# Second layer norm, router and shared feed-forward in one block, edge batches moved to the expert tiles

## The chip, the cores and the metric

The kernel runs on one core of a Trainium2 chip. Its engines are TensorE (PE, with PEld for the loading of its weights), VectorE (DVE), ScalarE (ACT), GpSimd (POOL) and SyncE (SP), whose queue issues DMAs. They run on their own and wait for each other by semaphores. The metric is the device time of one execution in microseconds, as the median of several.

## The reference, cut to what matters

Four sub-layers are added to `x` (1250 x 512), each on a layer norm of it: a graph network, a feed-forward with experts, a second graph network with attention over edges, and a feed-forward with triangular weights. The change touches the second, and a part of the third that is worked out beside it.

```python
x = x + L0_gnn(layernorm(x), ...)
x = x + L0_ffn(layernorm(x))            # this one
x = x + L1_gnn(layernorm(x), edge_weight, edge_index_t, ...)
x = x + L1_ffn(layernorm(x))

# L0_ffn: y = gelu(x @ Ws1 + bs1) @ Ws2 + bs2, plus two banks of 8 experts, each:
expert = argmax(softmax(x @ Wr + br)); gate = probability of that expert
y += gate * (gelu(x @ W1[expert] + b1[expert]) @ W2[expert] + b2[expert])

# L1_gnn needs, from the edges alone:
exp_e = exp(edge_weight - m);  row_sum = segment_sum(exp_e, src)
# the kernel holds it as a matrix A[dst, src] of summed exp_e, over all 41250 edges
```

`A` depends on edges and weights only, so it can be built at any time before the third sub-layer.

## The kernel before

The nodes are `NT` = 10 tiles of `P` = 128 rows and `NC` = 5 chunks of `CH` = 256 rows. The edges, sorted by destination, are `Q` = 108 groups of 384. Two groups (`PAIR`) make a **batch**, so there are 54.

A batch of `Graph` (`graph`, weighted) is built by two engines. VectorE's `make` writes one-hot rows `hot_src` and `hot_key` from two tables and then, in three weighs, `hot_w[0..2]` (the weight is split in three bf16 parts). TensorE's `multiply(b, s)` is six small bf16 products from `hot_w[s]`, for s = 0, 1, 2, into one PSUM bank per group. VectorE's `add` then adds the two banks to windows of `A`. There is one `hot_src` and one `hot_w[s]`, so a weigh of batch b+1 waits for multiply s of batch b. `sums` interleaves them on VectorE: rows, keys, weigh 0, weigh 1, the first add of the batch before, weigh 2, the second add. The window positions come by `bases`, a register load of up to four values ahead of every one or two batches. `graph.banks` sets in how many PSUM banks batches rotate: two (`PS[0]`, `PS[1]`, later `PS[4:6]`), so that multiply 0 of a batch waits for both adds of the batch before.

The batches stand, in this order: `FIRST_B` = 5, one in each chunk of the router; `SHARED_B` = 2 in each of chunks 1 to 4 of the shared feed-forward; `BANK_B[0]` = 8 alone ahead of the first bank of experts; one in each of 15 of the `ST` = 17 tiles of that bank; `BANK_B[1]` = 3 ahead of the second bank; 15 in its tiles.

The program is a row of blocks with a barrier between them. The order on each engine within a block is that of the code.

- `norm_phase("2", ...)` (L214 to L264) is a block of its own. SyncE issues the loads of router and shared weights and of `W1` (`early`, 8 x 512 KB). GpSimd clears `A` (13 thousand columns). VectorE gets mean and variance (L238), ScalarE the root (L252), VectorE the reciprocal (L240) and then `Xn` tile by tile (L246). TensorE turns each tile (L264) into one of four banks, ScalarE copies it to `XT` (L256).
- The router block (L1207 to L1402). For each chunk four f32 products (L1269) into one bank, `PS[6]`; ScalarE copies the logits (L1309), and the next chunk waits for that. After the fifth the logits are turned (L1276), and VectorE works out softmax, chosen expert (`hotx`), and a place (slot) for each node among the tiles of its expert. For this TensorE counts with two products (L1299, L1300), which stand behind all of `shared(0)`. `slot` (L1383) lets GpSimd scatter `Xn` to `routed` in memory, 20 indirect DMAs (L1255). `shared(c)` on TensorE is eight products up (L1285), then, once ScalarE has the gelu (L1316), four down (L1292); VectorE adds the result to `X` (L1400). Chunks 1 to 4 are a loop.
- The expert block (L1405 and on). For each bank `turn_x(0)`, `up(0)`, `turn_x(1)`, `turn_h(0)`, `up(1)`, then tiles: `turn_x(j + 1)` (L1487), multiply 0, `down(j - 1)` (L1513), multiply 1, `turn_h(j)` (L1506), multiply 2, `up(j + 1)` (L1498). On VectorE a tile is `bias(j)` (L1560) and `sums` of one batch. SyncE loads `xg` from `routed` (L1448) when the tile before is turned, and stores results (L1452); at the start of the block it loads `b1` and `W2` of bank 0, and in the first eight tiles `W1` of bank 1. GpSimd loads `b1` and `W2` of bank 1 over those of bank 0 as each expert is passed. The first load of bank 1 waits until bank 0's results are stored.

## Time and profile before

| | us |
|---|---|
| median of 3 runs (lowest, highest) | 906.92 (904.49, 909.62) |
| the profiled execution | 905.49 |
| its span in the trace | 903.7 |

| engine | busy us | share of the span |
|---|---|---|
| PE | 758.2 | 84% |
| DVE | 523.4 | 58% |
| ACT | 226.2 | 25% |
| POOL | 84.9 | 9% |

Busy time is a mean over stages that differ. The block of the second layer norm starts at 342.8 us of the span, the router at 361.8, the expert block at 458.2, and the one after it at 692.9. A row of the timeline gives the start, the time from the start of the first to the end of the last of its merged instructions, the engine, the line, and in brackets how long the engine was idle before and what ended that.

### The profile page before, as it was taken

The page shows a single profiled execution, that of the slowest core. Times are in us where ns is not written, and L with a number is a line of the kernel's source. Part 1 is how long each engine was busy: PE and PEld are TensorE (multiplying, and loading weights), DVE is VectorE, ACT ScalarE, POOL GpSimd, SP SyncE. Part 2 cuts the span into 40 slices and gives each one's busy share as a digit, 9 for nine tenths or more (in the row PEclk, how much of TensorE's full clock was granted, in tenths as well). Part 3 has the DMA queues.
Part 4 walks back from the last instruction along what each step waited for, and adds up shares of the span by engine and source line. Part 5 has one row for each costly group of instructions (what it writes and reads, how often), then busy time and mean ns, then how long its engine had stood idle before and what let it go on. Part 6 is the DMA issues. An engine that isn't in the chain of part 4 may idle for free. (4 is left out here: it accounts for less than half of the span.)

```text
span 903.7 us, 13482 instructions
## 1 busy us (share of the span) xinstructions
PE 758.2 (84%) x4069; PEld 549.8 (61%) x4070; DVE 523.4 (58%) x1206; ACT 226.2 (25%) x456; POOL 84.9 (9%) x109
## 2 busy tenths in 40 slices
PE   4998986999999973858867899979997699987786
PEld 2655544776678773335546677657774577765554
DVE  4488886492302577765665566666661675276432
ACT  3511113213121112020000233323333475011231
POOL 7000000000000004017000110100002320000000
PEclk9999995999999975997975999999999699999799
DMA  9900000000300007005060673533223420200011
GB/s 321 395 2 1 1 1 1 1 1 0 114 1 1 0 1 234 3 35 192 0 243 25 205 246 119 169 101 103 93 100 126 152 66 1 94 0 1 23 43 48
DMA packets 40196, 73.71 MB, mean 82 GB/s; under 512 B 3711, under 2 KB 13763, under 8 KB 40026
## 3 DMA queue, kind: packets, MB, share of 16 engines
q1 hardware_dynamic: 35010, 57.18, 18.1%
q0 software_dynamic: 4736, 15.49, 5.4%
q10 hardware_dynamic: 408, 0.50, 0.2%
q8 instruction: 25, 0.41, 0.2%
q14 instruction: 17, 0.14, 0.1%
HBM read 47.65 MB, written 25.51 MB: 81 GB/s over the span
## 5 line engine op out<-in xcount | busy, mean ns | idle before, releaser
L361 PE MATMUL PS<-hot_key_a,hot_w_a 128*128 128x160 bf16 x972 | 99.6, 248 | 31.7 <-DVE A L324 29.2
L361 PEld LDWEIGHTS PS<-hot_key_a,hot_w_a 128*128 128x128 bf16 x972 | 81.3, 105 | 64.5 <-issue 25.5
L202 DVE TENSOR_TENSOR hot_w_a<-hot_src_a,part 128x768 bf16<-128x768 bf16 x162 | 88.2, 555 | 23.4 <-PE PS L361 14.7
L462 PE MATMUL PS<-XT,w_gate 128*128 128x256 f32 x320 | 83.6, 388 | 1.8 <-ACT G L469 1.8
L480 PE MATMUL PS<-w_gnn,XT 128*128 128x512 f32 x160 | 78.3, 618 | 2.0 <-DMA w_gnn<-in_gnn_w 2.0
L1498 PE MATMUL PS<-W,xgT 128*128 x272 | 67.6, 392 | 1.5 <-ACT xgT L1582 1.5
L1513 PE MATMUL PS<-W,hT 128*128 x136 | 65.4, 603 | 1.6 <-ACT hT L1591 1.6
L462 PEld LDWEIGHTS PS<-XT,w_gate 128*128 128x128 f32 x320 | 55.5, 190 | 8.3 <-ACT G L469 2.2
L361 PEld LDWEIGHTS PS<-hot_key_c,hot_src_c 128*128 128x128 bf16 x324 | 26.5, 102 | 48.3 <-DVE hot_key_c L195 28.5
L1498 PEld LDWEIGHTS PS<-W,xgT 128*128 128x128 f32 x272 | 50.1, 194 | 7.8 <-issue 2.2
L361 PE MATMUL PS<-hot_key_c,hot_src_c 128*128 128x160 bf16 x324 | 41.5, 245 | 13.2 <-DVE hot_key_c L195 12.7
L684 DVE TENSOR_TENSOR mix<-PS,dis_all 128x512 f32<-128x512 f32 (+1 forms) x24 | 14.0, 594 | 60.5 <-PE PS L779 59.6
L195 DVE TENSOR_TENSOR hot_src_a<-iota,srow 128x768 bf16<-128x768 bf16 x54 | 30.1, 557 | 29.1 <-issue 25.0
L480 PEld LDWEIGHTS PS<-w_gnn,XT 128*128 128x128 f32 x160 | 28.7, 196 | 26.4 <-issue 23.9
L779 PE MATMUL PS<-Cr,HP0hi 128*128 128x512 f32 (+1 forms) x120 | 41.7, 364 | 2.0 <-DVE HP0lo L662 2.0
L779 PE MATMUL PS<-Cr,HP1hi 128*128 128x512 f32 (+1 forms) x120 | 42.3, 366 | 0.0
L779 PE MATMUL PS<-Cr,HP1lo 128*128 128x512 f32 (+1 forms) x120 | 42.0, 363 | 0.0
L779 PE MATMUL PS<-Cr,HP0lo 128*128 128x512 f32 (+1 forms) x120 | 41.4, 361 | 0.0
L324 DVE TENSOR_TENSOR A<-A,PS 128x160 f32 x108 | 34.3, 317 | 10.1 <-PE PS L361 7.9
L324 DVE TENSOR_TENSOR C<-C,PS 128x160 f32 x108 | 34.0, 315 | 8.2 <-PE PS L361 7.5
L1955 PE MATMUL PS<-AT,mix_w 128*128 (+1 forms) x100 | 26.1, 415 | 12.7 <-ACT H L2029 12.7
L469 ACT ACTIVATE G<-PS,bcol 128x256 f32<-128x256 f32 x40 | 18.9, 474 | 71.0 <-PE PS L462 71.0
(270 smaller groups left out, 1288.8 us busy)
## 6 DMA issues: line engine op xcount, KB each, us to landing
routed<-zeros SPq DMA_DIRECT2D x2, 4352.0 KB, 25.7
xg<-routed SPq DMA_DIRECT2D x34, 256.0 KB, 2.6
expert_out<-yo SPq DMA_DIRECT2D x34, 256.0 KB, 2.0
W<-in_W_sp SPq DMA_DIRECT2D x16, 512.0 KB, 8.6
X<-in_x SPq DMA_DIRECT2D x8, 512.0 KB, 5.4
W<-in_W_fq SPq DMA_DIRECT2D x8, 512.0 KB, 4.4
W<-in_W_fq POOLq DMA_DIRECT2D x8, 512.0 KB, 6.3
w_gnn<-in_gnn_w SPq DMA_DIRECT2D x2, 1024.0 KB, 13.1
```

The lines of the kernel that those rows point to most:

```text
L195: return dve.tensor_tensor(to.rearrange("p r (m t) -> p r m t", t=2), iota[:, 0:n].rearrange("p (m t) -> p m t", t=2).unsqueeze(1).to_broa ...
L202: return dve.tensor_tensor(to.rearrange("p r (m t) -> p r m t", t=2), hot.rearrange("p r (m t) -> p r m t", t=2), pairs(part[:, m, :, :, : ...
L324: dve.tensor_tensor(window, window, self.bank(i, p)[:, 0:KW].rearrange("p (b w) -> p b w", w=W), ALU.add).then_inc(self.added, 1)
L361: mm = pe.matmul(self.bank(i, p)[:, 0:KW], rows[:, r, :], self.hot_key[:, p, r, :], start=(j == 0 and (s == 0 or not self.weighted)), stop ...
L462: m = pe.matmul(PS[4 + g % 2][:, 0:CH], w_gate[l][:, k, g * P:(g + 1) * P], XT[:, k, ds(c * CH, CH)], start=(k == 0), stop=(k == KD - 1))
L469: act.activation(G[:, g, ds(c * CH, CH)], PS[4 + g % 2][:, 0:CH], ACT.Sigmoid, bias=bcol[:, col:col + 1]).then_inc(gated, 1)
L480: m = pe.matmul(PS[6 + j][:, :], XT[:, k, t * P:(t + 1) * P], w_gnn[l][:, k, :], start=(k == 0), stop=(k == KD - 1))
L684: dve.tensor_tensor(mix[:, f % 2, 0:n], PS[f][:, 0:n], dis_all[:, cols], ALU.mult).then_inc(y_done[l], 1)
L779: m = pe.matmul(PS[f][:, 0:n], part_of[:, s, f * P:(f + 1) * P], Cr[:, s, at:at + n], start=(s == 0 and i == 0), stop=(s == NT - 1 and i = ...
L1498: m = pe.matmul(PS[0][:, 0:FF], xgT[:, k, :], W1[b][:, ds(e * (KD * FF) + k * FF, FF)], start=(k == 0), stop=(k == KD - 1))
L1513: m = pe.matmul(PS[2][:, :], hT[:, f, :], W2[:, ds(e * (2 * D) + f * D, D)], start=(f == 0), stop=(f == 1))
L1955: m = pe.matmul(PS[s % 2][:, 0:CH], wt[0][:, k, s * P:(s + 1) * P], XT[:, k, ds(c * CH, CH)], start=(k == 0), stop=(k == s))
```

## The change

The block of the norm is gone; its work opens the router's block. ScalarE now normalises (one operation with `shift` = -mean * rstd as bias and `rstd` as scale), and VectorE copies the turned tiles to `XT`. On TensorE turns and router chunks alternate, and the logits go to `PS[4]` and `PS[5]` in turn. No batch stands in the router or in chunks 0 and 1 of the shared feed-forward; chunks 2 to 4 have two each. The two counting products stand behind `shared_up(0)` and ahead of `shared_down(0)`. The loops over chunks are written out for TensorE and VectorE. Two batches stand ahead of bank 0 (one at the block's start, one in the first tiles' opening), none ahead of bank 1. The tiles of a bank have 2, 1, 2 batches (written out) and then 1, 2, 1, 2 in three rounds of a loop: 23 each, 46 in all. The expert block has four banks for batches, `PS[4:8]`. The tensors of both blocks share one `area`, in which `W2` has a place from the start: SyncE loads five experts of it behind `W1`, and the rest and `b1` once the scatter is done.

The diff, cut to its core:

```diff
-        def norm_phase(tag, Xn=None, XT=None, sync=None, have_stats=False, pool=None):
...
-            FIRST_B, SHARED_B, TILE_B = NC, 2, 1
-            BANK_B = 8, _left - 8
+            SHARED_B, SHARED_FROM = 2, 2
+            BANK_B = 2, 0
+            PEELED = (2, 1, 2), (2, 1, 2)
+            BODY = (1, 2, 1, 2), (1, 2, 1, 2)
+            ROUNDS = [(ST - 2 - len(PEELED[b])) // len(BODY[b]) for b in range(2)]
+            IN_TILES = [sum(PEELED[b]) + ROUNDS[b] * sum(BODY[b]) for b in range(2)]
...
                     load_w1(sp, 0)
+                    load_w2(sp, 0, range(W2_EARLY))
+                    sp.wait_ge(scattered, 2 * NT * 16)
+                    sp.dma_start(b1[:, :], a["b1_sp"]...).then_inc(b1_in, 16)
+                    load_w2(sp, 0, range(W2_EARLY, NE))
                 @block.gpsimd
                 def _(pool):
+                    pool.memset(A[:, :, :], 0.0).then_inc(a_cleared, 1)
...
                 @block.tensor
-                    pe.wait_ge(sw_in, 64)
+                    def turn(t):
+                        pe.wait_ge(normed, t + 1)
+                        after(pe, saved, t - RING + 1)
+                        for k in range(KD):
+                            tr = pe.transpose(PS[t % RING][:, k * P:(k + 1) * P], Xn[:, t, k * P:(k + 1) * P], ident[:, :])
+                        tr.then_inc(xposed, 1)
                     def router(c):
-                        after(pe, lt, c)
+                        pe.wait_ge(saved, TPC * c + TPC)
+                        after(pe, lt, c - 1)
                         for k in range(KD):
-                            if k:
-                                graph.multiply(pe, c, k - 1, c % 2)
-                            m = pe.matmul(PS[6][0:2 * NE, 0:CH], ...)
+                            m = pe.matmul(PS[4 + c % 2][0:2 * NE, 0:CH], ...)
-                    for c in range(NC):
+                    for t in range(4):
+                        turn(t)
+                    pe.wait_ge(rw_in, 32)
+                    router(0)
+                    for c in range(1, NC):
+                        if c < NC - 1:
+                            turn(TPC * c + 2)
+                            turn(TPC * c + 3)
                         router(c)
...
-                    shared(0)
+                    shared_up(0)
                     pe.wait_ge(hot_ready, 1)
                     pe.matmul(PS[6][:, 0:2 * NT * NE], tri[:, :], flat, ...).then_inc(prefix, 1)
                     pe.matmul(PS[7][:, 0:2 * NT * NE], ones[:, :], flat, ...).then_inc(prefix, 1)
-                    with pe.Fori(1, NC) as c:
-                        edges = SHARED_B * c + (FIRST_B - SHARED_B)
-                        shared(c, edges)
+                    shared_down(0)
+                    for c in range(1, NC):
+                        shared_up(c, SHARED_B * (c - SHARED_FROM) if c >= SHARED_FROM else None)
+                        shared_down(c)
                 @block.scalar
+                    def norm(t):
+                        act.activation(Xn[:, t, :], X[:, t, :], ACT.Identity, bias=shift[:, t:t + 1],
+                                       scale=rstd[:, t:t + 1]).then_inc(normed, 1)
+                    for t in range(6):
+                        norm(t)
+                    act.wait_ge(rw_in, 32)
+                    for c in range(NC):
+                        if c < 2:
+                            norm(TPC * c + 6)
+                            norm(TPC * c + 7)
+                        logits(c)
                 @block.vector
-                    graph.make(dve, 0, 0)
-                    dve.wait_ge(a_cleared, 1)
-                    for c in range(NC):
-                        graph.sums(dve, c, 1, c % 2)
+                    dve.scalar_tensor_tensor(out=shift[:, :], in0=mv[:, :, 0], scalar=-1.0, in1=rstd[:, :], ...)
+                    for t in range(NT):
+                        dve.wait_ge(xposed, t + 1)
+                        dve.tensor_copy(XT[:, :, t * P:(t + 1) * P], PS[t % RING]...).then_inc(saved, 1)
...
                     dve.tensor_copy(slot[:, :], slotf[:, :]).then_inc(slots_ready, 1)
+                    shared(0)
                     for b in range(2):
                         ch.mark(tt(past[:, :, :], ...))
...
-                    shared(0)
-                    with dve.Fori(1, NC) as c:
-                        graph.sums(dve, SHARED_B * c + (FIRST_B - SHARED_B), SHARED_B, FIRST_B % 2)
+                    graph.make(dve, 0, 0)
+                    for c in range(1, SHARED_FROM):
                         shared(c)
+                    dve.wait_ge(a_cleared, 1)
+                    for c in range(SHARED_FROM, NC):
+                        graph.sums(dve, SHARED_B * (c - SHARED_FROM), SHARED_B, 0)
+                        shared(c)
...
-                graph.banks = PS[4:6]
+                graph.banks = PS[4:8]
...
-                        graph.products(pe, b_bank[b], BANK_B[b], b_bank[b] % 2)
+                        for k in range(min(BANK_B[b], 1)):
+                            graph.products(pe, b_bank[b], 1, b_bank[b] % 2)
                         turn_x(0)
                         up(0, e0)
                         turn_x(1)
+                        graph.products(pe, b_bank[b] + 1, BANK_B[b] - 1, (b_bank[b] + 1) % 2)
                         turn_h(0)
                         up(1, e1)
...
-                        def tile(j, odd):
+                        def tile(j, batch, n, p, last):
                             turn_x(j + 1)
+                            graph.multiply(pe, batch, 0, p)
+                            if n == 2:
+                                graph.multiply(pe, batch, 1, p)
                             down(j - 1, e_down)
+                            if n == 2:
+                                graph.multiply(pe, batch, 2, p)
+                                graph.multiply(pe, batch + 1, 0, 1 - p)
+                            else:
+                                graph.multiply(pe, batch, 1, p)
                             turn_h(j)
+                            if n == 2:
+                                graph.multiply(pe, batch + 1, 1, 1 - p)
+                                graph.multiply(pe, batch + 1, 2, 1 - p)
+                            else:
+                                graph.multiply(pe, batch, 2, p)
                             up(j + 1, e_up)
```

What this does to the order on TensorE, at three places. At the norm and router, `Xn` is the normalised input, `XT` its transpose, `wr` the router's weights, `hot_w_a` a batch. Before:

```order
L264 MATMUL PS<-ident,Xn 128x128 x40
L216 UNCONDITIONAL_BRANCH
L1260 UNCONDITIONAL_BRANCH
L1269 MATMUL PS<-XT,wr 16x256
L361 MATMUL PS<-hot_key_a,hot_w_a 128x160 x6
L1269 MATMUL PS<-XT,wr 16x256
L361 MATMUL PS<-hot_key_a,hot_w_a 128x160 x6
L1269 MATMUL PS<-XT,wr 16x256
```

After (a name's number tells tensors apart that share a place):

```order
L1258 MATMUL PS<-ident,Xn_3790 128x128 x16
L1265 MATMUL PS<-XT_3791,wr 16x256 x4
L1258 MATMUL PS<-ident,Xn_3790 128x128 x8
L1265 MATMUL PS<-XT_3791,wr 16x256 x4
L1258 MATMUL PS<-ident,Xn_3790 128x128 x8
L1265 MATMUL PS<-XT_3791,wr 16x256 x4
L1258 MATMUL PS<-ident,Xn_3790 128x128 x8
L1265 MATMUL PS<-XT_3791,wr 16x256 x8
```

The forty turns are cut into four runs among the router's products, and the batch's products between them are gone.

At the logits' turn and the counting products (`tri`, `ones`), before:

```order
L1276 MATMUL PS<-ident,LT 128x16 x10
L1285 MATMUL PS<-XT,ws 128x256 x8
L1292 MATMUL PS<-ws,HS 128x512 x4
L1299 MATMUL PS<-hotx,tri 128x160
L1300 MATMUL PS<-hotx,ones 128x160
```

After:

```order
L1279 MATMUL PS<-ident,LT 128x16 x10
L1289 MATMUL PS<-XT_3791,ws_3792 128x256 x8
L1305 MATMUL PS<-hotx,tri 128x160
L1306 MATMUL PS<-hotx,ones 128x160
L1298 MATMUL PS<-ws_3793,HS 128x512 x4
L1289 MATMUL PS<-XT_3791,ws_3792 128x256 x8
L1298 MATMUL PS<-ws_3793,HS 128x512 x4
```

The counting products moved ahead of the four down products, and chunk 1 follows with no batch in it.

In an expert tile (`xg` the tile's input, `hT` and `h` its hidden layer), before:

```order
L1487 MATMUL PS<-ident,xg 128x128 x4
L361 MATMUL PS<-hot_key_a,hot_w_a 128x160 x6
L1513 ISA
L1513 MATMUL PS<-W,hT 128x512
L1513 ISA
L1513 MATMUL PS<-W,hT 128x512
L361 MATMUL PS<-hot_key_a,hot_w_a 128x160 x6
L1506 MATMUL PS<-ident,h 128x128 x2
L361 MATMUL PS<-hot_key_a,hot_w_a 128x160 x6
```

After, a tile with two batches:

```order
L1510 MATMUL PS<-ident,xg 128x128 x4
L308 MATMUL PS<-hot_key_a,hot_w_a 128x160 x12
L1536 ISA
L1536 MATMUL PS<-W_3788,hT 128x512
L1536 ISA
L1536 MATMUL PS<-W_3788,hT 128x512
L308 MATMUL PS<-hot_key_a,hot_w_a 128x160 x12
L1529 MATMUL PS<-ident,h 128x128 x2
L308 MATMUL PS<-hot_key_a,hot_w_a 128x160 x12
```

Each place that held one multiply (six products) holds two.

## Rows read from the trace of the kernel before

**Rows 1.** Windows by stage: stretch, length, busy (records) per engine, clock, DMA.

```profile
342.80:385.40 42.60, 25.89 (x170) 14.81 (x170) 33.05 (x61) 9.39 (x17) 12.71 (x10) 0.81 0.39 126
385.40:458.20 72.80, 53.19 (x278) 34.40 (x278) 41.80 (x112) 7.64 (x13) 20.49 (x20) 0.91 0.19 70
458.20:488.40 30.20, 19.09 (x144) 17.20 (x145) 24.19 (x53) 0.00 (x0) 0.00 (x0) 0.55 0.51 183
488.40:497.90 9.50, 7.75 (x29) 5.87 (x28) 1.53 (x5) 1.86 (x4) 0.00 (x0) 0.63 0.22 57
497.90:583.00 85.10, 81.88 (x542) 61.44 (x541) 55.16 (x120) 27.23 (x60) 10.92 (x21) 1.00 0.59 192
...
595.40:602.30 6.90, 5.15 (x26) 4.02 (x27) 1.70 (x5) 1.86 (x4) 0.00 (x0) 1.00 0.22 76
602.30:683.80 81.50, 81.50 (x542) 61.62 (x541) 52.72 (x115) 27.21 (x60) 0.00 (x0) 1.00 0.28 94
```

**Rows 2.** Timeline of the norm: start, length, engine, line, operation, idle before.

```profile
342.82 10.90 POOL L1203 MEMSET A<- 128x12960 f32 x1 [106.00 <-POOLq L1144]
...
344.71 9.29 DVE L246 TENSOR_SCALAR Xn<-X,mv,rstd 128x512 f32<-128x512 f32 x1
...
354.06 6.96 PE L264 MATMUL PS<-ident,Xn 128*128 128x128 f32 x40 [14.39 <-DVE Xn L246]
```

**Rows 3.** Timeline of the kernel's start, GpSimd, ScalarE and VectorE.

```profile
3.37 10.90 POOL L886 MEMSET C<- 128x12960 f32 x1
...
8.22 1.52 ACT L1012 ACTIVATE staged<-X,shift,rstd 128x512 f32<-128x512 f32 x2 [0.43 <-DVE shift L911]
...
8.03 0.16 DVE L911 SCALAR_TENSOR_TENSOR shift<-mv,rstd 128x2 f32<-128x2 f32 x1
```

**Rows 4.** Windows view, half a microsecond in which TensorE's granted clock rises.

```profile
358.50:359.00 0.50, 0.50 (x5) 0.50 (x4) 0.00 (x0) 0.38 (x1) 0.00 (x0) 0.54 1.10 350
```

**Rows 5.** Timeline of routing and shared feed-forward.

```profile
385.44 0.79 PE L1276 MATMUL PS<-ident,LT 16*128 16x16 f32 x10 [0.65 <-ACT LT L1309]
...
394.73 2.02 DVE L1361 TENSOR_TENSOR run<-run,PS 128x16 f32<-128x16 f32 x10 [4.19 <-PE PS L1300]
...
400.57 0.18 DVE L1383 CAST slot<-slotf 128x20 int32<-128x20 f32 x1
...
402.26 1.28 DVE L1400 TENSOR_TENSOR X<-X,PS 128x512 f32<-128x512 f32 x2
...
407.51 0.98 PE L361 MATMUL PS<-hot_key_a,hot_w_a 128*128 128x160 bf16 x6 [9.29 <-DVE A L324]
```

**Rows 6.** Timeline, TensorE, first product of two following shared chunks.

```profile
431.74 0.59 PE L1285 MATMUL PS<-XT,ws 128*128 x2
...
444.32 0.59 PE L1285 MATMUL PS<-XT,ws 128*128 x2
```

**Rows 7.** Timeline, VectorE in the batches ahead of bank 0.

```profile
474.78 0.56 DVE L195 TENSOR_TENSOR hot_src_a<-iota,srow 128x768 bf16<-128x768 bf16 x1 [0.69 <-issue]
```

**Rows 8.** Timeline of one expert tile of bank 1, TensorE, then VectorE.

```profile
640.32 0.60 PE L1487 MATMUL PS<-ident,xg 128*128 128x128 f32 x4
640.76 0.58 PE L361 MATMUL PS<-hot_key_a,hot_w_a 128*128 128x160 bf16 x6
...
643.56 0.58 PE L361 MATMUL PS<-hot_key_a,hot_w_a 128*128 128x160 bf16 x6
643.98 1.93 PE L1498 MATMUL PS<-W,xgT 128*128 x8
645.75 0.27 PE L1487 MATMUL PS<-ident,xg 128*128 128x128 f32 x1
...
640.63 0.42 DVE L1560 TENSOR_TENSOR h<-PS,b 128x256 f32<-128x256 f32 x1 [0.75 <-PE PS L1498]
641.57 0.56 DVE L195 TENSOR_TENSOR hot_src_a<-iota,srow 128x768 bf16<-128x768 bf16 x1 [0.52 <-issue]
...
644.99 0.31 DVE L324 TENSOR_TENSOR A<-A,PS 128x160 f32 x1
```

More of the change, by code:

```diff
@@ L1175, in load_w1, with load_w2 @@
                                  a[f"W1_{tag}"][e].rearrange("(k p) f -> p k f", p=P)).then_inc(w1_in, 16)
-            def load_w2(sp, b, W2, free=None):
+            def load_w2(sp, b, experts, free=None):
                 tag = ("sp", "fq")[b]
-                for e in range(NE):
+                for e in experts:
                     if b == 1:
@@ new lines, in build @@
+                start = rest("start", [P, 2, NE + 1])
+                start_row = rest("start_row", [P, 2 * NE])
+                slotf = rest("slotf", [P, 2 * NT])
+                tile_no = rest("tile_no", [1, ST])
+                past = rest("pastt", [1, ST, NE])
+                chosen = rest("chosen", [1, 2, ST])
+                (rmm, rT, lt, step, expd, hot_ready, prefix, slots_ready, s1, hs, s2, xadd,
+                 rconst, tri1, sw_in, rw_in, stat, root, inv, shifted, normed, xposed, saved) = sems(
+                    ctx2, "router_mm", "logits_turned", "logits", "route_step", "route_exp",
+                    "hot_ready", "prefix_mm", "slots_ready", "shared1_mm", "shared_h",
+                    "shared2_mm", "shared_added", "route_consts", "tri_ones",
+                    "shared_w_in", "router_w_in", "stat2", "root2", "inv2", "shifted2", "normed2", "x_turned2", "x_saved2")
@@ L1383, in _, with shared @@
                     dve.tensor_copy(slot[:, :], slotf[:, :]).then_inc(slots_ready, 1)
+                    def shared(c):
+                        for j in range(TPC):
+                            dve.wait_ge(s2, TPC * c + j + 1)
+                            x_t = tile_of(X, TPC * c + j)
+                            tt(x_t, x_t, PS[4 + j][:, :], ALU.add).then_inc(xadd, 1)
+                    shared(0)
                     for b in range(2):
@@ L1437, in free @@
                                        a["b1_fq"][e:e + 1, :].to_broadcast([P, FF])).then_inc(b1_again, 16)
[L1438 removed]
+                    load_w2(pool, 1, range(NE), free)
                 @block.sync
```

227 lines of the change are left out of this document (96 added, 131 removed).

## Prediction

> **What bounds the kernel now.** I read the busy shares first: TensorE leads, but its share is an average over stages, so I cut the middle of the kernel at its block and loop boundaries [rows 1]. Three kinds of stage show. In both loops over expert tiles TensorE is busy almost throughout (81.9 of 85.1 us and 81.5 of 81.5 us) at full clock: there it is the bound, and work put in costs its own length. In the layer norm and the router with a batch in each chunk (42.6 us, TensorE 25.9, VectorE 33.1) and in the batches that stand alone (30.2 us, TensorE 19.1 at clock 0.55) nobody is full; the chains between engines set the time. The shared feed-forward (72.8 us, TensorE 53.2) holds one long hole. The change moves 16 batches: 5 leave the router, 2 the shared stage, 6 the lone row ahead of bank 0 and 3 that ahead of bank 1; all go into the tiles, where 30 become 46. The sum is: what the emptied stages lose, less what the tiles gain.
>
> **A. Norm and router, 342.8 to 385.4.** Before, VectorE's first normalisation takes 9.29 us, because GpSimd's memset of `A` runs from 342.82 for 10.90 us; TensorE starts at 354.06 [rows 2]. After, ScalarE normalises. At the kernel's start it did the same operation beside a memset of the same size in 0.71 us apiece (two in 1.52), and VectorE's small `shift` operation took 0.16 us there [rows 3]. Table load, root, reciprocal and shift end near 344.9, the first tile near 345.8. TensorE then has ten turns of 0.43 us (640.32 to 640.76 is one of that size) and five routers of 1.71 us, four f32 products like those of an up, 1.77 from 643.98 to the next tile's 645.75 [rows 8]: 12.9 us at full clock. It will not have it at once: on resuming at 354.06 it ran at 0.50 until 358.5 to 359.0 [rows 4], so I take 4.6 us at half speed, which costs 2.3 us. ScalarE (0.71 a tile) and VectorE's copies (0.6 each, by the adds of two tiles from PSUM in 1.28 [rows 5], which read more) both keep ahead of a half-speed turn (0.85). Two banks alternate for the logits, so the wait between chunks goes. TensorE ends at 345.8 + 12.9 + 2.3 = 361.0; 0.65 later the logits are turned, against 385.44 [rows 5]: **-23.8 us**.
>
> One price here has no row: VectorE's copy out of PSUM beside the memset. The normalisation that was held reads and writes SBUF alone; the shift has two tensor inputs and was not held [rows 2, 3]. Ends: free, or held until 353.7. If held, router 0 starts at 355.0, the low clock lasts until about 359.6, and 11.2 us of work end at 368.5: 7.4 us worse. I take free, since the only operation held was a one-input SBUF one. The Trainium skill (SBUF — State Buffer, "SBUF: two separate sides") says that one port pair of SBUF is an exclusive lock between a GpSimd operation and a VectorE operation in a two-port mode (or with two SBUF inputs, where GpSimd reads); its page VectorE: DVE Perf Modes ("Why PSUM operands drop a tier") adds that a PSUM operand rules the two-port mode out. By that rule the copy is free, and the trace agrees as far as it goes (9.29 held, 0.16 not); a guess that any VectorE work is held would give the 7.4 us.
>
> **B. Routing and shared feed-forward, 385.44 to 458.17.** Before, VectorE is done with the hot rows at 390.5, but the prefix products stand behind `shared(0)`, and it waits 4.19 us for them; slots are ready at 400.75, and TensorE then idles 9.29 us until the adds of a batch whose making stood behind all that [rows 5]. After, the prefix stands ahead of `shared_down(0)`: VectorE goes on at 391.0, slots at 397.0. TensorE meanwhile does down 0 (3.4 us, to 394.3), up 1 (3.4, to 397.8) and down 1 (0.6 for the gelu, to 401.9), with no batch to wait for. VectorE adds tile 0 and 1 (1.3), finishes the tile tables (1.6), makes batch 0 (2.7) by 402.9, adds chunk 1 by 404.2, and starts batch 1 at 404.9. Chunk 2 on TensorE: first half to 404.8, then a wait for batch 0's adds (after batch 1's first two weighs) until about 408.3, then to 414.9. So this hole is 3 us for 9.3, and I take it as too short to cost the clock, which the 9.29 us cost (mean 0.91 over the stage, [rows 1]). Chunks 3 and 4 cost 12.5 to 12.6 each, as a chunk does now [rows 6], less some 0.3 each since the loop is written out; last chunk to block change 13.9. Block ends near 440.7: **-17.5 us**. The scatter (26 us from 397.3) and the three late `W2` loads behind it end near 433, and are hidden; with the block 8 us shorter they would not be.
>
> **C. Block start to the first expert tile.** Before 30.2 + 9.5 us [rows 1]. After one batch runs while `xg` lands (some 3 us; the eight `W2` loads are gone from the queue), then turn 0.44, copy 0.76, up 1.77, turn 0.44, batch 1.25, turn 0.21, up 1.77: 9.6 us at full clock. The lone batches' stage shows that single bursts with waits lose the clock; at half the 5.9 us of work take up to 4 us more. I take 12: **-27.7 us**, ends 9.6 and 13.5.
>
> **D. Tiles of a bank.** 15 tiles in 81.5 us are 5.43 each. A batch is three multiplies of 0.42 (643.56 to 643.98) [rows 8], 1.25 us. With eight two-batch and seven one-batch tiles TensorE alone needs 81.5 + 10.0 = 91.5. VectorE: bias to bias, a one-batch tile takes 640.63 to 645.30, less some 0.4 of waits, 4.3 us; a second batch adds 3.3 (641.57 to 645.30 less the waits) and the load of four registers instead of two 0.5 (idle 0.69 there against 0.52 in all in the tile) [rows 7, 8]. A pair of tiles is 12.1 for TensorE and 12.4 for VectorE: level. By hand, from a two-batch tile's start: turn, two multiplies, down, third multiply until 3.45; VectorE's bias 0.31, rows 1.75, first weigh ready 3.65: TensorE waits to 3.72. Turn and multiply to 4.77; the last multiply needs the third weigh, which is behind the add that waits for the third multiply: ready 4.89, TensorE 4.96, up done 7.15 rather than 6.68. The next bias comes 0.9 late, at 8.33, which the one-batch tile hides (turn_h is due at 10.2, gelu ready at 9.2), and VectorE is back level at its end. Pair 12.58, bank 7 x 12.58 + 7.15 = 95.2: **+13.8 us** for bank 1. Bank 0 has 3.6 us of waits on loads now (85.1 - 81.5), of which the longer tiles hide perhaps half: 97.2, **+12.1 us**. The four banks `PS[4:8]` let TensorE begin a batch before the last one's adds; that is assumed in this schedule.
>
> **E. From bank 0 to bank 1.** The three batches leave, but `xg` still comes at 595.4 after the last store, so nothing is won; of the 12.4 us from 583.0 to 595.4 between the stages [rows 1] some 4 are the tail's work and the rest is now idle, about as long as the 9.29 us that cost the clock in [rows 5], and the 6.9 us up to the first tile become 9.5, as they were ahead of bank 0 at clock 0.63 [rows 1]. The last `W2` load, issued about 1 us after the last down, lands before it is needed. With 0.4 for the late bias at each bank's end: **+3.3 us**.
>
> Sum: -23.8 - 17.5 - 27.7 + 12.1 + 13.8 + 3.3 = -39.8. The profiled execution took 905.5, so 865.7; the median of the runs is 906.9, 1.4 above it: **867**.
>
> **Rivals.** (1) VectorE's copies are held by the memset: 867 + 7.4 = 874. For: VectorE's 9.29; against: the 0.16. (2) The tiles stay at TensorE's own length: 2 x 91.5 with the load waits, 5 to 7 us less, and clock kept in C 2 us: 859. For: VectorE idles 0.75 in each tile now; against: the third multiply, which gates add and weigh. (3) VectorE bounds the pairs, with more register work per batch in the longer loop body (13.5 a pair): 2 x 7 x 0.9, 880. (4) Other side: tiles and batches fall into lockstep, each engine waiting once per multiply for the other, and a second batch costs what the second of a pair cost alone, 4.6 us (the 7.7 us of a pair in the lone row, 3.1 and 4.6), on top of the tile rather than 1.25 or 1.7 within it: 16 x 4.6 = 74 in place of 26, so 867 + 48 = 915. It decides against the change from 2.5 us more per two-batch tile than forecast. Against: with four banks no multiply waits for adds of the batch just before. (5) The holes of A to C are kept by something the trace puts elsewhere: gain of A to C halved (-34), 901, faster still by a little.
>
> **How the numbers follow.** Forecast's case 0.60, rival 1 0.08, 2 0.16, 3 0.12, 4 0.02, 5 0.02. The range reaches from rival 2 to rival 3 without their far ends: 857 to 881, which leaves out rivals 4 and 5 and the tails. A measurement of this kernel tells about 0.5% (4.5 us) from no change. Faster by more: 0.97; within: 0.015; slower: 0.015, rival 4's main part.
>
> **What would show it.** Right: ScalarE's ten normalisations from 345 at 0.7 us beside the memset; VectorE copies of 0.6 from 346; logits turned near 361.7; one block change fewer; TensorE idle under 4 us between slots and chunk 2; first expert tile near 429; tile pairs of 12.4 to 12.7 with waits of 0.2 to 0.3 on the weighs; clock low after the bank change. Wrong: a copy of 8 us; a pair over 13.5; a fall of the clock within the tiles; `b1` or `W2` waited for at the block's start.

## The result and the profile after

| | before | after |
|---|---|---|
| median of 4 runs | 905.7 us (902.76 to 909.62) | 864.05 us (860.88 to 864.78) |
| profiled execution | 905.5 us | 864.78 us, span 863.0 |
| ratio after to before | | 0.9531, 95% interval 0.9486 to 0.9576 |

The change takes about 42 us off; 867 was predicted, within 857 to 881. The profiled execution lost 40.7 us where the sum of the steps said 39.8. The windows of after, cut where its stages end (columns as in [rows 1]):

```profile
342.80:362.00 19.20, 15.70 (x81) 9.39 (x81) 7.79 (x22) 11.10 (x18) 11.85 (x10) 0.84 0.96 309
362.00:413.90 51.90, 46.01 (x242) 29.91 (x242) 38.16 (x102) 7.61 (x13) 21.23 (x20) 1.00 0.51 189
413.90:423.60 9.70, 7.64 (x62) 6.51 (x63) 6.22 (x14) 1.86 (x4) 0.00 (x0) 1.00 0.29 82
423.60:522.80 99.20, 93.29 (x686) 70.98 (x685) 76.30 (x175) 26.76 (x60) 11.22 (x21) 1.00 0.53 166
522.80:536.10 13.30, 4.26 (x11) 1.42 (x9) 1.60 (x5) 1.85 (x4) 1.27 (x2) 0.90 0.37 108
536.10:547.30 11.20, 9.42 (x26) 7.11 (x27) 0.42 (x1) 1.86 (x4) 0.00 (x0) 0.51 0.17 48
547.30:643.30 96.00, 92.81 (x685) 71.14 (x684) 74.62 (x171) 26.80 (x60) 0.00 (x0) 1.00 0.24 80
```

They answer to [rows 1] in this way: norm and router 42.6 to 19.2, routing and shared feed-forward 72.8 to 51.9, block start to first tile 39.7 to 9.7, bank 0's tiles 85.1 to 99.2, between the banks 19.3 to 24.5, bank 1's tiles 81.5 to 96.0. In the shared stage TensorE is busy for 46.0 of 51.9 us and the clock is 1.00 throughout, where it was 0.91. What is new is the sixth row: 11.2 us at clock 0.51, behind a stretch in which TensorE did 4.3 us of work in 13.3.

The norm in the timeline of after (answers to [rows 2]):

```profile
342.79 10.90 POOL L1224 MEMSET A<- 128x12960 f32 x1 [106.36 <-POOLq L1091]
...
344.88 2.22 ACT L1315 ACTIVATE Xn<-X,shift,rstd 128x512 f32<-128x512 f32 x3 [0.49 <-DVE shift L1355]
...
345.75 1.54 PE L1258 MATMUL PS<-ident,Xn 128*128 128x128 f32 x6 [6.12 <-ACT Xn L1315]
346.90 0.69 DVE L1359 COPY XT<-PS 128x512 f32<-128x512 f32 x1 [2.06 <-PE PS L1258]
```

TensorE starts 3 us into GpSimd's memset instead of after it, and VectorE's copies out of PSUM are not held: all ten (346.9 to 358.1) last 0.68 to 0.69 us, the ones beside the memset, which ends at 353.7, and the ones behind it.

The shared feed-forward in TensorE's timeline of after (answers to the last row of [rows 5] and to [rows 6]):

```profile
362.00 0.79 PE L1279 MATMUL PS<-ident,LT 16*128 16x16 f32 x10 [0.56 <-ACT LT L1320]
...
383.59 0.57 PE L308 MATMUL PS<-hot_key_a,hot_w_a 128*128 128x160 bf16 x6 [1.31 <-DVE A L271]
...
390.52 0.59 PE L1289 MATMUL PS<-XT,ws 128*128 128x256 f32 x2
...
394.78 0.57 PE L308 MATMUL PS<-hot_key_a,hot_w_a 128*128 128x160 bf16 x6 [0.56 <-DVE A L271]
...
401.71 0.59 PE L1289 MATMUL PS<-XT,ws 128*128 128x256 f32 x2
```

The 9.29 us hole is 1.31, and the third chunk lasts 11.2 us (390.52 to 401.71) where one lasted 12.6.

TensorE's two largest waits of the tile stages, from 423 to 645 us of after (engine and line, what it waited for, us in total, times, longest), and one of the nine for `hot_w_a` in its place:

```profile
PE PS L1510 <- DMA xg<-routed: 8.8, 2, 7.8
PE PS L308 <- DVE hot_w_a L202: 8.1, 9, 1.3
```

```profile
478.38 0.58 PE L308 MATMUL PS<-hot_key_a,hot_w_a 128*128 128x160 bf16 x6
479.61 0.58 PE L308 MATMUL PS<-hot_key_a,hot_w_a 128*128 128x160 bf16 x6 [0.65 <-DVE hot_w_a L202]
...
477.58 0.56 DVE L195 TENSOR_TENSOR hot_src_a<-iota,srow 128x768 bf16<-128x768 bf16 x1 [0.45 <-issue]
478.06 0.65 DVE L195 TENSOR_TENSOR hot_key_a<-iota,key 128x960 bf16<-128x960 bf16 x1
478.92 1.02 DVE L202 TENSOR_TENSOR hot_w_a<-hot_src_a,part 128x768 bf16<-128x768 bf16 x2 [0.21 <-DVE hot_key_a L195]
```

TensorE waits for a weighed row, and VectorE, which makes it, had sat idle for nothing that the profile shows ("issue") just before. So the tiles hold a wait whose price the trace of this kernel alone does not give. The 7.8 us wait for `xg` is the change of banks:

```profile
526.35 1.98 PE L1536 MATMUL PS<-W,hT 128*128 x4 [0.55 <-ACT hT L1619]
536.13 1.11 PE L1510 MATMUL PS<-ident,xg 128*128 128x128 f32 x4 [7.80 <-DMA xg<-routed]
538.00 3.78 PE L1521 MATMUL PS<-W,xgT 128*128 x8 [0.76 <-ACT xgT L1610]
```

Each up of this stretch lasts 3.78 us where it lasts 1.93 in the tiles: the low clock.

### The profile page after: what moved, and what is told of

It is laid out like the page before. It is cut to its first block and busy times, and to the rows that moved or that the text cites. A ratio compares the mean times of both kernels' runs of the same rounds, so it can differ in the third digit from the quotient of the medians.

```text
span 863.0 us, 13246 instructions
## 1 busy us (share of the span) xinstructions
PE 745.0 (86%) x4069; PEld 541.6 (63%) x4070; DVE 509.9 (59%) x1207; ACT 227.0 (26%) x456; POOL 85.2 (10%) x109
## 3 DMA queue, kind: packets, MB, share of 16 engines
q1 hardware_dynamic: 35010, 57.18, 19.3%
## 5 line engine op out<-in xcount | busy, mean ns | idle before, releaser
L308 PE MATMUL PS<-hot_key_a,hot_w_a 128*128 128x160 bf16 x972 | 88.0, 233 | 11.5 <-DVE hot_w_a L202 8.1
L308 PEld LDWEIGHTS PS<-hot_key_a,hot_w_a 128*128 128x128 bf16 x972 | 72.6, 98 | 36.9 <-issue 28.9
L202 DVE TENSOR_TENSOR hot_w_a<-hot_src_a,part 128x768 bf16<-128x768 bf16 x162 | 85.5, 553 | 7.4 <-DVE hot_key_a L195 5.3
L308 PE MATMUL PS<-hot_key_c,hot_src_c 128*128 128x160 bf16 x324 | 41.5, 245 | 13.2 <-DVE hot_key_c L195 12.7
L427 PEld LDWEIGHTS PS<-w_gnn,XT 128*128 128x128 f32 x160 | 28.8, 197 | 26.5 <-issue 24.0
L1614 ACT ACTIVATE h<-h 128x256 f32<-128x256 f32 x34 | 14.2, 416 | 113.9 <-DVE h L1591 113.9
L726 PE MATMUL PS<-Cr,HP1hi 128*128 128x512 f32 (+1 forms) x120 | 42.6, 368 | 0.0
L1591 DVE TENSOR_TENSOR h<-PS,b 128x256 f32<-128x256 f32 x34 | 14.4, 425 | 43.0 <-PE PS L1521 29.1
L699 ACT ACTIVATE XT<-mix 128x512 f32<-128x512 f32 (+1 forms) x24 | 12.7, 555 | 96.4 <-DVE mix L644 96.4
## 6 DMA issues: line engine op xcount, KB each, us to landing
w_gnn<-in_gnn_w SPq DMA_DIRECT2D x2, 1024.0 KB, 13.3
```

The lines of the kernel that those rows point to most:

```text
L202: return dve.tensor_tensor(to.rearrange("p r (m t) -> p r m t", t=2), hot.rearrange("p r (m t) -> p r m t", t=2), pairs(part[:, m, :, :, : ...
L308: mm = pe.matmul(self.bank(i, p)[:, 0:KW], rows[:, r, :], self.hot_key[:, p, r, :], start=(j == 0 and (s == 0 or not self.weighted)), stop ...
L427: m = pe.matmul(PS[6 + j][:, :], XT[:, k, t * P:(t + 1) * P], w_gnn[l][:, k, :], start=(k == 0), stop=(k == KD - 1))
L726: m = pe.matmul(PS[f][:, 0:n], part_of[:, s, f * P:(f + 1) * P], Cr[:, s, at:at + n], start=(s == 0 and i == 0), stop=(s == NT - 1 and i = ...
L1591: dve.tensor_tensor(h[:, :], PS[0][:, 0:FF], b1[:, ds(e * FF, FF)], ALU.add).then_inc(h_sum, 1)
```

## The experiments

My theory, step by step: the memset held VectorE's normalising and nothing else (A); VectorE's register work in loops is what makes the two-batch tiles long, and had made the shared chunks long (D, B; the views do not list register work, so the name is my reading of idle time marked "issue"); the PSUM banks carry the schedule (D); the hole between the banks hangs on one load (E). The rivals stand in the expectations. All medians are set beside that of the changed kernel, 864.05; I take 4 us as what two such medians can tell apart. The kernel before took a median of 905.4 to 906.2 us beside the other runs and 903.6 beside the last two, so a comparison across series holds to some 0.3%.

| kernel | median, us | ratio to before, 95% |
|---|---|---|
| changed kernel | 864.05 | 0.9531 (0.9486 to 0.9576) |
| normalising on VectorE | 874.1 | 0.9654 (0.9632 to 0.9676) |
| the same, memset behind it | 866.32 | 0.9575 (0.9542 to 0.9608) |
| tiles written out | 852.79 | 0.9434 (0.9402 to 0.9467) |
| two PSUM banks | 875.67 | 0.9660 (0.9632 to 0.9688) |
| batches by themselves | 877.09 | 0.9672 (0.9634 to 0.9711) |
| `xg` early | 861.11 | 0.9508 (0.9474 to 0.9542) |
| before, chunks written out | 900.35 | 0.9941 (0.9919 to 0.9963) |
| written out and `xg` early | 850.93 | 0.9388 (0.9353 to 0.9423) |
| the same, no wait for stores | 851.57 | 0.9414 (0.9390 to 0.9438) |
| the same, two batches in the hole | 845.85 | 0.9344 (0.9320 to 0.9367) |

### Who is held by the memset

```diff
-            dve.scalar_tensor_tensor(out=shift...)
-            for t in range(NT): dve.tensor_copy(XT..., PS...)
+            for t in range(NT):
+                dve.tensor_scalar(Xn[:, t, :], X[:, t, :], mv[:, t, 0:1], rstd[:, t:t + 1],
+                                  ALU.subtract, ALU.mult).then_inc(normed, 1)
-            norm(t) on ScalarE
+            act.copy(XT..., PS...) on ScalarE
```

> The changed kernel with the second layer norm's normalising moved back to VectorE and the copies of the turned rows to ScalarE, as in the kernel before; GpSimd still fills the list A at the start of the block. Theory (the fill holds VectorE's writes of these rows): VectorE's first normalising lasts until the fill ends near 353.7, as the 9.29 us one did before, TensorE's first turn starts near 354 instead of 345.8, and the time rises by some 8 us less what of it the fill would have held otherwise: about 872. Rival (the gain of the step came from elsewhere, and who normalises does not matter): turns start within 1 us of where they do now, 864 to 865.

And with that, in a second kernel:

```diff
-            pool.memset(A[:, :, :], 0.0).then_inc(a_cleared, 1)
...
+            pool.wait_ge(normed, NT)
+            pool.memset(A[:, :, :], 0.0).then_inc(a_cleared, 1)
             pool.wait_ge(slots_ready, 1)
```

> As the run with the norm on VectorE, but GpSimd's fill of the list A waits until the eight normalisings are through. Theory (the fill holds VectorE): each normalising lasts 0.5 to 0.7 us from 344.7 on, turns start near 346, and the time is that of the changed kernel, 863 to 866. Rival (these normalisings are long of themselves, or wait for something else): the first still lasts some 9 us and the time is near 872, as in the run with the fill early.

Measured: 874.1 and 866.32. The normalising line of the first kernel, then of the second (count, shortest/median/longest in ns, first and last start):

```profile
L1359 DVE TENSOR_SCALAR Xn<-X,mv,rstd x10: 528/534/9290, 343.3 to 356.2; 128x512 f32<-128x512 f32 x10
```

```profile
L1360 DVE TENSOR_SCALAR Xn<-X,mv,rstd x10: 540/544/546, 344.4 to 348.5; 128x512 f32<-128x512 f32 x10
```

One of ten lasts 9.29 us with the memset alongside, none with the memset behind. In the first kernel the logits are turned 28.1 us after the memset's start (341.43 to 369.53), in the changed kernel 19.2 us (342.79 to 362.00), so the hold costs 8.9 us; the medians differ by 10.1. The second kernel differs from the first in the memset's place alone: 7.8 us less by the medians. Its logits are turned at 361.31, and its interval overlaps the changed kernel's. So the hold costs some 8 to 10 us, and either edit removes it: giving the norm to ScalarE or moving the memset. That VectorE's normalising (SBUF to SBUF, one input) is held and its copy out of PSUM is not is now shown; which property decides is not, since the two differ in their operation and in their source. The rule of the Trainium skill that the prediction weighed (SBUF — State Buffer, "SBUF: two separate sides") agrees with both rows, 9.29 us held and 0.54 not.

### The loops of the tiles

```diff
-            PEELED = (2, 1, 2), (2, 1, 2)
-            ROUNDS = [(ST - 2 - len(PEELED[b])) // len(BODY[b]) for b in range(2)]
+            PEELED = tuple((2, 1, 2) + (1, 2, 1, 2) * 3 for b in range(2))
+            ROUNDS = [0, 0]
```

> The changed kernel with all 15 expert tiles of each bank written out, no loop. Theory (in the loops, VectorE's register work ahead of its first instructions makes it late for the two-batch tiles, on whose copies TensorE waits 0.35 to 1.25 us): two-batch tiles last 6.8 us everywhere instead of 7.25 to 8.3, TensorE's 8 us of waits in them go, and the time is about 855 to 857. Rival (VectorE's copies and adds are what is late, by their own lengths): the waits stay, 863 to 865; or the longer program costs the queues of instructions something, above 865.

The edit writes the loops out on TensorE and VectorE; ScalarE and SyncE keep theirs. Measured 852.79, 11.3 us less: the theory's direction, a little past its 855 to 857. The two stretches of tiles in it are 94.1 and 92.4 us, 5.1 and 3.6 less than after's 99.2 and 96.0:

```profile
422.20:516.30 94.10, 92.68 (x685) 71.13 (x684) 76.36 (x175) 27.55 (x60) 11.23 (x21) 1.00 0.55 176
...
538.40:630.80 92.40, 92.40 (x686) 71.48 (x686) 74.97 (x171) 27.50 (x60) 0.00 (x0) 1.00 0.27 84
```

TensorE is now busy without a gap in bank 1, and its waits for `hot_w_a` (8.1 us in the changed kernel) are gone. The one-batch tiles were at 5.43 and stay there; the two-batch tiles go to 6.78, except the third tile of bank 0, which was never in the loop and stays long (8.08 and 8.45) with a wait for `xg` behind it. The changed kernel says the same by itself: the last four tiles of its bank 1 stand outside the loop too, and the two-batch ones among them take 6.8 us (one runs from 624.30 to 631.10). Those in the loops take 7.25 to 8.26, except the first at 6.79. The last two two-batch tiles of bank 0, which are in the loop, are 2.0 us longer together than those of bank 1, out of the 3.2 us between the banks. VectorE's groups from 423 to 523 us show where the time goes; of the changed kernel, and then of this one (busy, mean ns, idle time before them and what ended it):

```profile
L202 DVE TENSOR_TENSOR hot_w_a<-hot_src_a,part 128x768 bf16<-128x768 bf16 x70 | 36.9, 553 | 4.0 <-DVE hot_key_a L195 2.9 <-PE PS L308 0.8
...
L195 DVE TENSOR_TENSOR hot_src_a<-iota,srow 128x768 bf16<-128x768 bf16 x23 | 12.8, 557 | 9.0 <-issue 9.0
L1591 DVE TENSOR_TENSOR h<-PS,b 128x256 f32<-128x256 f32 x15 | 6.4, 425 | 9.4 <-issue 7.8 <-PE PS L1521 1.5
```

```profile
L202 DVE TENSOR_TENSOR hot_w_a<-hot_src_a,part 128x768 bf16<-128x768 bf16 x69 | 36.4, 553 | 1.9 <-PE PS L308 1.2
...
L195 DVE TENSOR_TENSOR hot_src_a<-iota,srow 128x768 bf16<-128x768 bf16 x23 | 12.8, 556 | 6.0 <-issue 6.0
L1592 DVE TENSOR_TENSOR h<-PS,b 128x256 f32<-128x256 f32 x16 | 6.8, 424 | 8.1 <-PE PS L1522 4.8 <-issue 3.3
```

The operations are as long as before; what shrinks is the idle time of no visible cause ahead of a batch's rows and ahead of the bias, 9.0 to 6.0 and 7.8 to 3.3, and the 2.9 us between the keys and the weighing, nearly all of it the 0.21 of the looped tiles above, are gone. In its place stands a wait for TensorE (4.8), which is how an engine that is ahead looks. That the loops cost the time is shown. That they cost it on VectorE rests on these rows and on TensorE's waits for `hot_w_a`, since no run wrote out one engine's loop alone; that it is register work isn't shown. The span is 12.1 us shorter (863.0 to 850.9), so 3.4 of it lie outside the tiles: the first tile starts 1.4 us earlier and the change of banks is 2.4 us shorter in this execution. The first looks like scatter: in the five kernels with the same code up to there it starts anywhere from 422.2 to 423.9. What makes the second stays open.

### The PSUM banks

```diff
-                graph.banks = PS[4:8]
+                graph.banks = PS[4:6]
```

> The changed kernel with two PSUM banks for the edge batches instead of three. Theory: the batch that would have used the third bank waits for VectorE's add of the batch two before it, so that each two-batch tile and each shared chunk is longer by 1 us or more: 880 to 890. Rival (two are enough, since VectorE is only a batch behind): 864 to 866.

(The changed kernel has four banks, not three as I wrote there, and the edit touches only the tiles' block, not the shared chunks.) Measured 875.67, 11.6 us more; less than the 880 to 890 expected, though the rival's "two are enough" falls. The batches' multiplies over the whole kernel, this kernel and then after:

```profile
L308 PE MATMUL PS<-hot_key_a,hot_w_a 128*128 128x160 bf16 x972 | 87.9, 233 | 26.0 <-DVE A L271 24.8 <-PEq L1169 1.2
```

```profile
L308 PE MATMUL PS<-hot_key_a,hot_w_a 128*128 128x160 bf16 x972 | 88.0, 233 | 11.5 <-DVE hot_w_a L202 8.1 <-DVE A L271 2.3 <-PEq L1169 1.2
```

Waits for the adds rise from 2.3 to 24.8 us while the 8.1 for the weighed rows are swallowed, 14.5 net, and the span is 11.4 longer. A two-batch tile takes 8.1 us (424.10 to 432.24). So banks are worth 1.3 us for each written-out two-batch tile and 0.3 to 0.8 for a looped one, which was late anyway.

### What the batches in the tiles are worth, and what the block is

```diff
-            BANK_B = 2, 0
+            BANK_B = 10, 8
-            PEELED = (2, 1, 2), (2, 1, 2);  BODY = (1, 2, 1, 2), (1, 2, 1, 2)
+            PEELED = (1, 1, 1), (1, 1, 1);  BODY = (1, 1, 1, 1), (1, 1, 1, 1)
```

> The merged block of the changed kernel, but with one batch in each expert tile and 10 and 8 batches by themselves ahead of the banks. Theory (moving the batches into the tiles is worth more than the block): the two-batch tiles go from 7.4 to 5.5 us, so 28 us less in the tiles, and 18 lone batches cost 2 to 3 us each, 40 to 55 more: 875 to 895. Rival (the lone batches run at TensorE's pace of 1.4 us and nothing else changes): 862 to 866.

Measured 877.09, 13.0 more than the changed kernel and still 29 less than before. Its windows, from the block's start:

```profile
413.90:445.20 31.30, 21.39 (x182) 17.34 (x181) 29.10 (x66) 0.00 (x0) 0.00 (x0) 0.75 0.03 9
452.50:537.50 85.00, 81.84 (x541) 61.29 (x540) 55.32 (x120) 27.19 (x60) 11.33 (x21) 1.00 0.60 192
537.50:575.90 38.40, 26.93 (x182) 20.29 (x181) 25.16 (x58) 3.72 (x8) 1.27 (x2) 0.78 0.18 54
575.90:657.30 81.40, 81.40 (x541) 61.57 (x540) 52.58 (x115) 27.21 (x60) 0.00 (x0) 1.00 0.29 94
```

The tiles are back at 85.0 and 81.4, the 85.1 and 81.5 of [rows 1]: 28.8 us less than in the changed kernel. The first tile starts at 452.5 instead of 423.6, 28.9 more for eight batches, 3.6 each, at clock 0.75 with VectorE busy for 29.1 of 31.3 us. Between the banks it is 38.4 instead of 24.5, 13.9 more, 1.7 each: there half their time falls into the hole that the load of `xg` leaves. A batch costs 1.8 us in a tile, a mean over both banks. Both halves of the theory hold: 28.8 less in the tiles, 42.8 more for the lone batches, though at their cheap end. (The edit also lets all lone batches of a bank run at its start; two of bank 0 had stood apart.) So of the change's 42 us some 13 come from having the batches in the tiles rather than by themselves, and 29 from the rest. The hold of the memset is 8 to 10 of these; the emptied router and shared stage, the prefix ahead of the shared products, the `W2` loads issued early and the block less were not taken back one by one, so how the other 20 divide among them is not shown.

### The shared chunks of the kernel before

```diff
-                    with pe.Fori(1, NC) as c:
+                    for c in range(1, NC):
                         ...
-                    with dve.Fori(1, NC) as c:
+                    for c in range(1, NC):
                         graph.sums(...)
```

> The kernel before with the loops over its shared chunks written out on TensorE and VectorE, nothing else. Theory (VectorE's register work in the loop, 1.2 us behind each chunk's adds, is what made the chunks 12.6 us): chunks of 11.3 us, 4 to 5 us less, about 901. Rival (the prediction's figure: writing out gives 0.3 us a chunk): about 1 us less, 904 to 906.

Measured 900.35 against 906.18 for before in the same series; the interval excludes no change, though not by much. The profiled spans differ by 2.9 us (903.7 and 900.8), which is four chunks at 0.7; the medians differ by 5.8, and the other 2.9 us have no place in the traces. VectorE at the start of a chunk, in the kernel before:

```profile
432.05 0.69 DVE L1400 TENSOR_TENSOR X<-X,PS 128x512 f32 x1 [1.03 <-PE PS L1292]
433.96 0.56 DVE L195 TENSOR_TENSOR hot_src_a<-iota,srow 128x768 bf16<-128x768 bf16 x1 [1.22 <-issue]
```

and in the one written out, where a chunk is 11.8 (426.73 to 438.56):

```profile
438.76 0.69 DVE L1400 TENSOR_TENSOR X<-X,PS 128x512 f32<-128x512 f32 x1 [1.03 <-PE PS L1292]
439.94 0.56 DVE L195 TENSOR_TENSOR hot_src_a<-iota,srow 128x768 bf16<-128x768 bf16 x1 [0.49 <-issue]
```

The time hits the theory's 901 in part by luck, for the size per chunk lies between: 12.6 to 11.8 or 11.9, not 11.3 and not 12.3. The changed kernel's chunks, 11.0 to 11.2 us from batch to batch, show no idle time there at all; which part of the change takes the last 0.7 wasn't tried.

### The hole between the banks

```diff
                         if b == 1:
-                            sp.wait_ge(per[0][1], ST)
-                        load_x(0)
+                            pass
+                        if b == 0: load_x(0)
...
+                        if b == 0:
+                            sp.wait_ge(per[0][1], ST)
+                            sp.dma_start(xg[:, :], routed[1][0:P, :]).then_inc(per[1][0], 16)
                         for j in range(ST - 3, ST):
                             store(j)
```

> The changed kernel with the second bank's first load of tokens issued ahead of the first bank's last stores on SyncE's queue. Theory (TensorE's 7.8 us hole at the change of banks, and the lower clock of 0.51 behind it, hang on this load alone): the hole shrinks to 1 or 2 us and the clock stays at 1.00, 8 to 12 us less: 852 to 856. Rival (the last expert's weights and biases, which land some 6 us after the last tile, are late next): 3 to 5 us less, 859 to 861.

> The changed kernel with all tiles written out and the second bank's first load issued early: both edits together. If they are independent, the two gains add: 843 to 848. Rival (with the tiles faster, transfers of weights, or the load, come too late and take some of it back): 849 to 855.

Measured 861.11 and 850.93, 2.9 and 1.9 us less than without the early load, neither beyond what these medians tell apart and not the 8 to 12 of the theory; both come out at the figures of the rivals (859 to 861, and 849 to 855). In the trace the early load gives 4.6 us: from the turn of bank 0's last tokens to the third turn of bank 1 it is 27.9 us (513.78 to 541.64), where the changed kernel has 32.4 (514.88 to 547.30). The clock did not stay. Timeline of the kernel with `xg` early:

```profile
528.63 0.65 PE L1514 MATMUL PS<-ident,xg 128*128 128x128 f32 x4 [1.41 <-issue]
...
532.38 10.86 SPq L1474 DMA_DIRECT2D xg<-routed  x3
...
535.74 1.01 PE L1514 MATMUL PS<-ident,xg 128*128 128x128 f32 x4 [3.71 <-DMA xg<-routed]
...
538.23 3.62 PE L1525 MATMUL PS<-W,xgT 128*128 x8
```

The first turn comes 7.5 us earlier (528.63, not 536.13), but the second tile's tokens are issued only at 532.38, since SyncE's queue first waits for the landing of bank 0's last store. So I moved that wait:

```diff
                         for j in range(ST - 3, ST):
                             store(j)
-                        sp.wait_ge(y_out, 16 * ST)
+                        if b == 1:
+                            sp.wait_ge(per[0][10], 16 * ST)
+                            sp.wait_ge(y_out, 16 * ST)
```

> As the run with both edits, and SyncE's wait for the landing of the first bank's last store is moved from the end of the first bank to the end of the second. Theory (in the run with the early load the hole only moved to the second load of tokens, which stood behind this wait in SyncE's queue): the last 6.0 us step between the turns of the second bank's first tiles shrinks to about 3.5, and the clock stays high: 3 to 7 us less than the run with both edits, 844 to 848. Rival (the last expert's weights, loaded on GpSimd's queue after the first bank's last tile, are then what the third tile waits for): 849 to 852.

Measured 851.57: nothing. The load is issued at 525.00, right behind the turn, as wanted, and yet:

```profile
524.31 0.65 PE L1517 MATMUL PS<-ident,xg 128*128 128x128 f32 x4 [1.41 <-issue]
525.00 13.04 SPq L1475 DMA_DIRECT2D xg<-routed  x3
...
530.76 1.12 PE L1517 MATMUL PS<-ident,xg 128*128 128x128 f32 x4 [3.04 <-DMA xg<-routed]
```

From issue to landing it takes 5.7 us, against 2.6 for the median `xg` load of the changed kernel. In the run with both edits, where the wait still stood, it was issued at 527.90 and took 2.6: issued 2.9 us earlier, it landed at the same time. `xg` is one buffer, so the load can't be issued before the first turn either. Neither my theory nor its rival named this. The last expert's weights, 512 KB, are issued on GpSimd's queue at 523.76. Issued 1.2 us behind them, as here, the load takes 5.7 us; issued 2.9 to 4.3 us behind them, in the other three runs with the early load, it takes 2.6 to 3.3. That the weights slow it down is therefore likely, but no run took them away.

The last run fills the hole instead:

```diff
-            PEELED = tuple((2, 1, 2) + (1, 2, 1, 2) * 3 for b in range(2))
+            PEELED = (2, 1, 2) + (1, 2, 1, 2) * 3, (1, 1, 1) + (1, 2, 1, 2) * 3
-            BANK_B = 2, 0
+            BANK_B = 2, 2
```

> As the run without the wait for stores, and two of the second bank's 23 edge batches are taken out of its first three tiles (one batch in each) and run by themselves at the start of that bank, where TensorE waits for tokens. Theory (the hole is there to be filled and the batches keep the clock at 1.00): two tiles shorter by 1.35 us each, the batches free: 2 to 4 us less than the run without the wait for stores. Rival (VectorE's preparing of a lone batch, 2 to 3 us each, is longer than what is left of the hole): 1 to 4 us more.

Measured 845.85, 5.7 us less by the medians and 4.9 by the spans, more than the 2 to 4 expected. The windows of the change of banks in four microsecond steps, without the two batches and with them (stretch, length, TensorE and the other engines, clock, DMA):

```profile
523.00:527.00 4.00, 1.92 (x10) 1.57 (x11) 0.00 (x0) 1.11 (x2) 1.28 (x2) 1.00 0.44 110
527.00:531.00 4.00, 0.96 (x5) 0.53 (x4) 0.43 (x1) 0.00 (x0) 0.00 (x0) 0.90 0.47 185
531.00:535.00 4.00, 3.01 (x10) 2.30 (x10) 0.00 (x0) 1.28 (x3) 0.00 (x0) 0.50 0.25 66
```

```profile
523.00:527.00 4.00, 3.67 (x41) 2.80 (x39) 3.10 (x8) 0.58 (x1) 1.27 (x2) 1.00 0.45 80
527.00:531.00 4.00, 2.65 (x13) 1.86 (x12) 2.28 (x6) 0.58 (x1) 0.00 (x0) 1.00 0.57 217
531.00:535.00 4.00, 3.01 (x22) 2.65 (x21) 0.42 (x1) 1.38 (x4) 0.00 (x0) 1.00 0.19 66
```

From the turn of bank 0's last tokens to the third turn of bank 1 it is 22.9 us (511.23 to 534.12) against 26.0 (510.74 to 536.76), although two batches were added: 3.1 us less. The batches put the first turn 1.7 us later, the second then waits less for its load (3.99 us from turn to turn, 6.45 without them), and the third step takes 3.68 us at clock 1.00 where it took 6.00 at 0.50. So 2.3 of the 3.1 are the clock's. Another 3.0 us are the two tiles that lost a batch. (The edit also moves bank 0's second batch to its start; the first tile there starts at 424.24, 0.3 later.) This is the fastest kernel of the series, some 2% under the changed one. The hole was filled only with the early load in place, so what the two batches win without it isn't known.

## Why the prediction was right, point by point

- **A**, -23.8 forecast, -23.4 measured (logits turned at 362.00; 361.7 forecast). ScalarE needs 0.80 for a tile rather than 0.71, which delays little, and the low clock ends some 3.3 us after TensorE's start (345.75 to about 349) where I took 4.6. Two small errors cancel here. Rival 1 (copies held) is out: 0.69 beside the memset. The runs with VectorE normalising show the price of a hold, 8 to 10 us. The other 14 or so of the 23.4 have no run of their own.
- **B**, -17.5 forecast, -20.8 measured (from 362.00 to the block change at 413.89). The direction and the mechanism of the hole hold: 3 forecast, 1.31 measured. The hole's part shows in chunk 2, 11.9 us for 13.0. The rest is the mis-sized term "12.5 to 12.6 each, ... less some 0.3 each since the loop is written out": chunk 3 took 11.2 for 12.2, and the last chunk up to the block change 12.2 for 13.6. The run of before with its chunks written out puts 0.7 us a chunk on the loops, where I took 0.3; the rest of the 1.4 isn't explained. That the prefix made the hole small is read from the order of the rows, not from a run without it.
- **C**, -27.7 forecast, -30.0 measured: 9.7 us, where I took 12 with ends of 9.6 and 13.5. The clock stayed at 1.00, the case that I had left for rival 2. The run with the batches by themselves shows the other side: with ten of them ahead of the bank the mean is 0.75, and eight more cost 28.9 us.
- **D**, +12.1 and +13.8 forecast, +14.1 and +14.5 measured (99.2 and 96.0). The pair of tiles was forecast at 12.58 and is 12.7 on average in bank 1 and 13.1 in bank 0. Schedule by hand and result agree within 0.8 us in bank 1, but in part by luck: forecast was 7.15 for every two-batch tile, and they are 6.8 outside the loop and 7.25 to 8.26 in it. The mis-sized term is VectorE's idle time in the loop. I took 0.69 ahead of a second batch's rows from [rows 7] and nothing between key and weighing; the looped tiles show 0.45 to 1.10 and 0.21. That is rival 3's mechanism at a tenth to six tenths of its price (13.5 a pair, where 12.58 was forecast). Rival 2 (TensorE's own length, 91.5) is what the tiles written out reach, 92.4. So rivals 2 and 3 were the same question, and the loop decides it. Four banks carry it, as assumed: two cost 11.6 us.
- **E**, +3.3 forecast, +5.2 measured (24.5 against 19.3), and as forecast it is the wait for `xg` and the lost clock. Forecast had 2.6 us more for the first tiles of bank 1; they take 11.2 at clock 0.51 against 6.9, 4.3 more: that is the mis-sized term, for I took a mean of 0.63.
- **The sum**: B and C gave 5.6 us more than forecast, A, D and E 5.0 less. That the total is within 1 us of -39.8 is luck in that measure; the parts are within 20% of their size except E.
- **Rival 4** (lockstep) and **5** (holes kept) are out: the second batch costs 1.35 us written out and 1.8 to 2.8 in loops, not 4.6, and no stage kept its hole. A batch by itself costs 3.6 us ahead of bank 0 and 1.7 between the banks, against 1.8 in a tile.

## What to carry to other kernels

Work that fits into the gaps of a stage whose bound is another engine is cheap there and dear by itself, so ask for the price of a unit in both places (here 1.8 us in a tile and 3.6 ahead of bank 0) and not only for its busy time. Where a wait leaves a hole anyway the unit is cheap by itself too (1.7 between the banks). When the second engine comes level with the first, look at its idle time marked "issue" at the head of each loop round: no wait for data shows there, about half of it went when the loops were written out, and that was worth 8.7 us in the tiles here. Where a transfer leaves a hole, an earlier issue may only move the wait to the next load on the same buffer; small independent work in the hole, on top of the early issue, won more (5.7 us), with the clock kept at 1.00 and two tiles relieved.

## What the runs showed of the hardware that I had not expected

- The granted clock fell some us after TensorE had stopped and came back late. At the change of banks of the changed kernel TensorE's last work ends at 528.3; the clock is 1.00 up to 532, 0.85 over 532 to 534 and 0.50 from 534 to 545, although TensorE works again from 536.13 and is busy for 9.4 of the 11.2 us up to 547.30; behind that it is 1.00. In the norm, with TensorE busy from 345.75 on, it is 0.50 from 346 to 349, 0.90 over the next half us and 1.00 from 349.5.
- Looping over tiles on TensorE and VectorE cost 8.7 us in the tiles, with the same operations in the same order at the same lengths (553 ns for a weighing in both).
- The same 256 KB load of `xg` lands 2.6 us after its issue as a median, and 5.7 us where it was issued 1.2 us behind the reload of a 512 KB weight; cause likely, not shown.
